# One core, gated cross-attention with a mixture of experts: the order of a weight split and a scatter on GpSimd, and a wait that is taken out

## The chip, the core and the metric

The kernel runs on one core of a Trainium2 chip. A core has a matrix engine (TensorE; PE in the profile, PEld its weight loads), three engines that work on rows of up to 128 partitions (VectorE or DVE, ScalarE or ACT, GpSimd or POOL), and SyncE (SP), which here only issues transfers. Each engine runs its own list of instructions in order; engines wait for each other at counting semaphores. The metric is the device time of one execution in microseconds. Before the change it was 1738.3 us, the median of three runs (1734.12 to 1741.03).

## The reference

For each of 32 batches, 112 rows `x` attend to 375 context rows and to themselves, with 8 heads of 64; then each row goes through 2 of 8 experts. Cut to what is computed:

```python
latents = layernorm(_layernorm(x), gamma_lat, beta_lat); media = layernorm(ctx_1024, gamma_media, beta_media)
kv = concat(media, latents * kv_gate)
q, k, v = latents @ Wq, kv @ Wk, kv @ Wv                  # 8 heads of 64
attn = softmax(where(valid, q * SCALE @ k.T, NEG_INF))
x = x + tanh(g_xattn) * ((attn @ v) @ Wout)
z = _layernorm(x)
bids = sigmoid(z @ conf_w.T + conf_b) * wealth            # 8 experts, the best 2 are taken
ffn_e = (silu(z @ gate_w[e].T) * (z @ up_w[e].T)) @ down_w[e].T
x = x + tanh(g_ffn) * sum(softmax(top_2(bids)) * ffn_e)
```

## The kernel before

There are two phases. The attention phase runs over the batches `b` = 0 to 31 in bodies; each engine has its own `body(b, p)` with `p = b % 2`. Bodies 0 and 1 are written out, bodies 2 to 27 are a loop over pairs (an even and an odd body), bodies 28 to 33 are written out again. A body has eight slots, one for each head `h`. TensorE computes the scores of the heads of batch b (`sims`), transposes the probabilities, multiplies them with the values, makes the projections of batch b+1 in pieces, transposes the rows of batch b+2, and finishes batch b-1 (heads, output projection, second norm). VectorE takes the masked maximum of each head's scores (`masked_max`, L834), makes the low halves of split numbers (L824, L840), and in odd bodies from 3 on the routing of two batches: `choose` (L900 to L925), `route_weights` (L937 to L944) in slot 6 and `route_place` (L951 to L959) in slot 7. In slot 6 of every body it also makes `z2`, the second norm of batch b-1 (`norm2`, L877), for which GpSimd has computed a reciprocal root (`rstd1`, L464 and L467).

The expert phase then runs over 63 tiles of routed rows. It needs the expert weights as two halves, a high and a low one. These are prepared during the attention phase, in 32 chunks, one for each batch: SyncE stages a chunk from `wffn` into `wr` (L317), GpSimd splits it (`split_weights`, L474 the high half as a copy, L477 the low half as a difference, both 128 x 1536), and SyncE stores the pair (L322) and stages the next chunk behind it. GpSimd's `scatter` (L491) writes the rows of two batches to their places by four indirect transfers, once VectorE has the row numbers (`slot_i`, L958).

The order of GpSimd's work is written out by hand in its `body`: mask of batch b+1 (L457), low half of the rows of batch b+2 (L450), root of batch b+3 (L436 to L444), root of the second norm (L464, L467), scatter, split. In bodies 30 and 31 the split comes first. SyncE's order is in `turn_of`: rows, mask, residual, then store of the split weights and the next staging load.

Of the kernel before, what the change touches and what calls it, by code (L numbers as in the profile page):

```python
# [15 lines left out]
B, S, D = 32, 112, 256  # L16
# [48 lines left out]
def build(nc, x, ctxt, mask, scal, lnw, wqkv, wout, confw, confbw, wffn, out):  # L65
# [4 lines left out]
    with ctx:  # L70
        def sem(name):
            return ctx.enter_context(nc.semaphore(name))
# [4 lines left out]
        def psum(name, shape, stack):  # L77
# [166 lines left out]
        s_bn1, s_mv1, s_rch1, s_rs1, s_z2, s_z2t, s_z2c, s_logit, s_lg = [sem(n) for n in (  # L244
            "s_bn1", "s_mv1", "s_rch1", "s_rs1", "s_z2", "s_z2t", "s_z2c", "s_logit", "s_lg")]
# [14 lines left out]
        def need(eng, semaphore, count):  # L260

            if not isinstance(count, int) or count > 0:
                eng.wait_ge(semaphore, count)

        def apart(eng):

            eng.sem_inc(s_carry, 1)

        def holds(b, lo, hi):

            return lo <= b <= hi if isinstance(b, int) else True
# [122 lines left out]
        def _(pool):  # L394
# [28 lines left out]
            def rstd(b):  # L423

                chain = [0]

                def link(ins):
                    chain[0] += 1
                    ins.then_inc(s_rch, 1)
                    pool.wait_ge(s_rch, b * 7 + chain[0])  # L430
                    apart(pool)

                pool.wait_ge(s_mv, b + 1)
                need(pool, s_z, b)
                apart(pool)
                link(nc.gpsimd.tensor_scalar(rs_t[:, :], mv[:, :, 1], EPS, None, ALU.add))  # L436
                link(nc.gpsimd.tensor_tensor(rs[:, :], rs_t[:, :], minus_half[:, :], ALU.pow))
                lat = rs[:, 3:4]
                link(nc.gpsimd.tensor_tensor(rs_t[:, 0:1], mv[:, 3, 1:2], lat, ALU.mult))
                link(nc.gpsimd.tensor_scalar(rs_t[:, 1:2], rs_t[:, 0:1], lat, EPS, ALU.mult, ALU.add))  # L440
                link(nc.gpsimd.tensor_tensor(rs_t[:, 2:3], rs_t[:, 1:2], minus_half[:, 0:1], ALU.pow))
                link(nc.gpsimd.tensor_tensor(lat, lat, rs_t[:, 2:3], ALU.mult))
                link(nc.gpsimd.tensor_tensor(shift[:, :], mv[:, :, 0], rs[:, :], ALU.mult))
                nc.gpsimd.tensor_scalar(shift[:, :], shift[:, :], -1.0, None, ALU.mult).then_inc(s_rstd, 1)  # L444

            def rows_lo(b, p):

                pool.wait_ge(s_zhi, b + 1)
                apart(pool)
                nc.gpsimd.tensor_tensor(zTs[p][:, 1, :, :], zT[:, :, :], zTs[p][:, 0, :, :].bitcast(F32), ALU.subtract).then_inc(s_zsplit, 1)  # L450

            def mask_bias(b, p):

                pool.wait_ge(s_mask[p], load_count(b, p, 16))
                need(pool, s_max, H * (b - 1))
                apart(pool)
                nc.gpsimd.tensor_scalar(madd[p][:, 0:SC].rearrange("q (j r) -> q j r", j=CJ),  # L457
                                        mraw[p][:, :].rearrange("q (r j) -> q j r", j=CJ),
                                        NEG, None, ALU.mult).then_inc(s_madd, 1)

            def rstd1(b):
                pool.wait_ge(s_mv1, b + 1)
                apart(pool)
                nc.gpsimd.tensor_scalar(rs1[:, 0:1], mv1[:, 1:2], EPS, None, ALU.add).then_inc(s_rch1, 1)  # L464
                pool.wait_ge(s_rch1, b + 1)
                apart(pool)
                nc.gpsimd.tensor_tensor(rs1[:, 1:2], rs1[:, 0:1], minus_half[0:S, 0:1], ALU.pow).then_inc(s_rs1, 1)  # L467

            def split_weights(b):

                pool.wait_ge(s_wst, 16 * (b + 1) if isinstance(b, int) else b * 16 + 16)
                need(pool, s_wput, b * 16)
                apart(pool)
                nc.gpsimd.tensor_copy(wparts[:, 0, :], wstage).then_inc(s_whi, 1)  # L474
                pool.wait_ge(s_whi, b + 1)
                apart(pool)
                nc.gpsimd.tensor_tensor(wparts[:, 1, :], wstage, wparts[:, 0, :].bitcast(F32), ALU.subtract).then_inc(s_wlo, 1)  # L477

            def scatter(pair):

                pool.wait_ge(s_slots, pair + 1)
                pool.wait_ge(s_zcopy, pair * 2 + 2)
                if isinstance(pair, int) and pair == PAIRS - 1:

                    pool.wait_ge(s_padw, 16 * E)
                    for t in range(AHEAD):
                        pool.wait_ge(s_xt[t], 16)
                apart(pool)
                for p in range(2):
                    for c in range(2):  # L490
                        pool.indirect_dma_start(xs[:, :], bass.IndirectOffsetOnAxis(ap=slot_i[:, c, p:p + 1], axis=0),  # L491
                                                zrow[:, p, c, :], None).then_inc(s_scat, 16)
# [5 lines left out]
            def load_tile(t, k):  # L498

                early = isinstance(t, int) and t < AHEAD  # L500
                row = pool.value_load(first_i[0:1, t:t + 1] if early else t_row_i[0:1, t:t + 1] if isinstance(t, int) else t_row_i[0:1, bass.ds(t, 1)],
                                      min_val=0, max_val=E * CAP)
                pool.dma_start(xt[k][:, :], xs[bass.ds(row, P), :]).then_inc(s_xt[k], 16)

            def body(b, p, j=None):
                if isinstance(b, int) and B - 2 <= b < B:
                    split_weights(b)
                if holds(b, 0, B - 2):
                    mask_bias(b + 1, 1 - p)
                if holds(b, 0, B - 3):  # L510
                    rows_lo(b + 2, p)
                if holds(b, 0, B - 4):
                    rstd(b + 3)
                if holds(b, 1, B):
                    rstd1(b - 1)
                if isinstance(b, int) and b == B:

                    pool.wait_ge(s_order, 1)
                    pool.wait_ge(s_padw, 16 * E)
                    pool.wait_ge(s_scat, 64 * (PAIRS - 1))  # L520
                    for t in range(AHEAD):
                        load_tile(t, t)
                if p == 1 and holds(b, 3, B + 1):
                    scatter((b - 3) // 2 if isinstance(b, int) else j - 1)
                if holds(b, 0, B - 3):
                    need(pool, s_z2, b)
                    split_weights(b)

            mask_bias(0, 0)
            rstd(0)  # L530
# [2 lines left out]
            rows_lo(1, 1)  # L533
            rstd(2)
            body(0, 0)
            body(1, 1)
            with pool.Fori(1, PAIRS - 2) as j:
                body(j * 2, 0, j)
                body(j * 2 + 1, 1, j)
# [924 lines left out]
```

## Time and profile before

| | |
|---|---|
| runs (median of 3) | 1738.3 us |
| profiled execution: time, span | 1738.3 us, 1736.7 us |
| PE busy | 1558.6 us, 90% |
| DVE busy | 948.8 us, 55% |
| ACT busy | 838.3 us, 48% |
| POOL busy | 613.7 us, 35% |
| mean granted clock of TensorE | 0.955 of full speed |
| POOL L477, 32 times | 111.2 us, 3474 ns each |
| POOL L474, 32 times | 47.0 us, 1470 ns each |
| POOL L491, 64 times | 62.5 us, 976 ns each |

The attention phase takes the first 1040 us or so, the expert phase the rest. Times of single instructions are given as start in us from the span's start and duration; "idle before, <- X" in brackets tells how long the engine had done nothing and whose work ended that. In the names, buffer numbers are left out: `z` is `z2` or the normed rows, `wparts` the two halves of a chunk, `madd` the mask, `pT` the transposed probabilities, `routed_rows` the buffer of the scatter.

### The profile page before, as it was taken

What the parts mean: (1) busy time and instruction counts of PE and PEld (TensorE: products, weight loads), DVE (VectorE), ACT (ScalarE), POOL (GpSimd) and SP (SyncE); (2) the same over time, 40 slices, a digit from 0 to 9 for tenths busy, and PEclk for the clock granted to TensorE, in tenths of its full rate; (3) what the DMA queues carried; (4) which work ended last, traced back from release to release, by engine and by line L of the source; (5) the groups of instructions that cost most, each with busy time, mean ns of one, the idle gap of its engine ahead of it and who ended that gap; (6) DMA issues with size and microseconds to landing.
All of it is one profiled execution on the core that took longest, in us unless ns stands there. A gap on an engine that the chain in (4) does not pass through costs nothing.

```text
span 1736.7 us, 39641 instructions
## 1 busy us (share of the span) xinstructions
PE 1558.6 (90%) x11946; PEld 1329.2 (77%) x11947; DVE 948.8 (55%) x2655; ACT 838.3 (48%) x1856; POOL 613.7 (35%) x663
## 2 busy tenths in 40 slices
PE   2799989989998998999999975999999999999955
PEld 1588778878877877877778764888888888888855
DVE  4477777677776777767777763323323223333311
ACT  1476667666666666665666642222323223232311
POOL 4244543544554354354455322122222222222211
PEclk9899999899999999999999976999999999999987
DMA  3133233422422333242242247831111583111173
GB/s 92 46 105 112 93 114 106 137 98 83 144 85 96 129 108 115 89 146 89 85 142 75 101 145 237 261 76 27 27 27 27 170 259 82 30 26 29 27 235 84
DMA packets 70908, 180.59 MB, mean 104 GB/s; under 512 B 11664, under 2 KB 33552, under 8 KB 70864
## 3 DMA queue, kind: packets, MB, share of 16 engines
q1 hardware_dynamic: 54464, 153.66, 26.5%
q0 software_dynamic: 15264, 24.25, 7.1%
q10 hardware_dynamic: 1136, 2.12, 0.4%
q8 instruction: 24, 0.39, 0.1%
q14 instruction: 20, 0.16, 0.0%
HBM read 106.91 MB, written 73.09 MB: 104 GB/s over the span
## 4 chain that ended last, share of the span: by engine, by line
PE 68%; DMA 9%; DVE 8%; issue 7%; ACT 3%; another core or an unknown queue 2%; POOL 2%; SPq 1%; DVEq 0%; POOLq 0%; ACTq 0%
PE fP L1185 21%; PE yP L1185 9%; PE gP L1185 9%; PE uP L1185 8%; DMA W<-split_experts 5%; PE simP L1233 4%; PE ptP L1243 4%; PE oP L1185 3%; PE aP L1371 3%; PE tP L1185 2%; DMA out<-ysb,xt 2%; PE fP L1201 1%; DMA xt<-routed_rows 1%; DMA mraw<-mask 1%
## 5 line engine op out<-in xcount | busy, mean ns | idle before, releaser
L1185 PE MATMUL fP<-zTs,ws 128*128 128x112 f32 (+1 forms) x1536 | 308.2, 353 | 27.7 <-DVE zT L811 27.3
L1185 PEld LDWEIGHTS fP<-zTs,ws 128*128 128x128 f32 x1536 | 242.5, 202 | 74.7 <-ACT zT L611 29.2
L1124 DVE TENSOR_TENSOR act_h<-uP,sg 128x512 f32<-128x512 f32 x126 | 87.2, 692 | 291.3 <-ACT sg L732 291.3
L1185 PE MATMUL gP<-W,xT 128*128 (+1 forms) x756 | 210.0, 414 | 35.4 <-issue 27.7
L732 ACT ACTIVATE sg<-gP 128x512 f32<-128x512 f32 x126 | 75.3, 598 | 292.2 <-PE uP L1185 292.2
L1185 PE MATMUL fP<-ws,zTs 128*122 128x512 f32 x768 | 207.6, 406 | 4.7 <-DVE kT L824 4.7
L1185 PEld LDWEIGHTS yP<-W,aT 128*128 128x128 f32 x1512 | 192.1, 194 | 10.1 <-issue 5.3
L1185 PE MATMUL yP<-W,aT 128*128 (+1 forms) x1512 | 194.0, 285 | 4.6 <-DVE aT L1128 4.6
L548 POOL DMA_INDIRECT out<-ysb,xt x63 | 100.6, 1596 | 275.5 <-ACT ysb L744 260.5
L1185 PE MATMUL uP<-W,xT 128*128 (+1 forms) x756 | 197.3, 397 | 0.0
L636 ACT ACTIVATE pr<-ms,nmax 112x488 f32<-112x488 f32 x256 | 179.7, 702 | 18.5 <-DVE nmax L834 18.5
L1185 PEld LDWEIGHTS gP<-W,xT 128*128 128x128 f32 x756 | 135.4, 192 | 61.6 <-issue 39.4
L834 DVE CUSTOM_DVE_ANT_0 ms<-simP,madd 112x488 f32<-112x488 f32 x256 | 169.1, 661 | 17.1 <-issue 7.8
L1128 DVE TENSOR_TENSOR aT<-aP,aT 128x512 fp32r<-128x512 f32 x126 | 86.5, 686 | 165.0 <-ACT aT L738 165.0
L840 DVE SCALAR_TENSOR_TENSOR pT<-ptP,pT 122x448 f16<-122x448 f32 x256 | 158.1, 618 | 28.5 <-ACT pT L643 24.7
L643 ACT ACTIVATE pT<-ptP 122x448 f16<-122x448 f32 x256 | 138.3, 540 | 68.0 <-PE ptP L1243 62.3
L1185 PEld LDWEIGHTS uP<-W,xT 128*128 128x128 f32 x756 | 145.3, 192 | 32.3
L1185 PEld LDWEIGHTS fP<-ws,zTs 128*122 128x122 f32 x768 | 133.1, 183 | 45.7 <-issue 12.2
L738 ACT ACTIVATE aT<-aP 128x512 fp32r<-128x512 f32 x126 | 75.1, 596 | 172.6 <-PE aP L1371 172.6
L1185 PE MATMUL oP<-v,pT 122*128 122x64 f16 x3072 | 135.8, 195 | 15.9 <-DVE ao L852 14.2
L1243 PE MATMUL ptP<-ident,pr 112*122 112x112 f32 x1024 | 147.1, 267 | 0.0
L1185 PEld LDWEIGHTS oP<-v,pT 122*128 122x128 f16 x3072 | 126.2, 99 | 22.1 <-issue 15.2
(196 smaller groups left out, 2396.4 us busy)
## 6 DMA issues: line engine op xcount, KB each, us to landing
split_experts<-wparts SPq DMA_DIRECT2D x32, 1536.0 KB, 6.6
W<-split_experts SPq DMA_DIRECT2D x64, 768.0 KB, 5.9
wr<-wffn SPq DMA_DIRECT2D x32, 768.0 KB, 8.0
xc<-ctxt SPq DMA_DIRECT2D x32, 375.0 KB
xt<-routed_rows POOLq DMA_DIRECT2D x63, 129.0 KB, 2.4
xl<-x SPq DMA_DIRECT2D x32, 112.0 KB
xres<-x SPq DMA_DIRECT2D x32, 112.0 KB, 7.9
out<-x SPq DMA_DIRECT2D x32, 112.0 KB, 1.9
```

The costliest lines, as they stand in the source:

```text
L548: pool.indirect_dma_start(out[:, :], bass.IndirectOffsetOnAxis(ap=xt[k][:, D:D + 1].bitcast(I32), axis=0), ysb[k % 2][:, :], None, compute ...
L636: nc.scalar.activation(pr[h % 2][:, :], ms[h % 2][:, :], ACT.Exp, bias=nmax[p][:, h:h + 1], scale=-1.0, accum_out=rsum[p][:, h:h + 1]).the ...
L643: nc.scalar.activation(pT[h % 2][:, 0, :, 0:S], ptP[h % 2][0:KR, :, 0:S], ACT.Copy, scale=P_TOP).then_inc(s_pthi, 1)
L732: nc.scalar.activation(sg[i][:, :], gP[i][:, :], ACT.Silu).then_inc(s_silu, 1)
L738: nc.scalar.activation(aT[q][i][:, 0, :, :], aP[i][:, :, :], ACT.Copy).then_inc(s_athi, 1)
L834: nc.vector.tensor_tensor_reduce(out=ms[h % 2][:, :], in0=simP[h % 2][0:S, 0:NK], in1=madd[p][:, :], scale=-SCALE, scalar=3.0e38, op0=ALU. ...
L840: nc.vector.scalar_tensor_tensor(out=pT[h % 2][:, 1, :, 0:S], in0=ptP[h % 2][0:KR, :, 0:S], scalar=P_TOP, in1=pT[h % 2][:, 0, :, 0:S], op0 ...
L1124: nc.vector.tensor_tensor(act_h[i][:, :], uP[i][:, :], sg[i][:, :], ALU.mult).then_inc(s_act, 1)
L1128: nc.vector.tensor_tensor(aT[q][i][:, 1, :, :], aP[i][:, :, :], aT[q][i][:, 0, :, :].bitcast(F32), ALU.subtract).then_inc(s_atlo, 1)
L1185: last = nc.tensor.matmul(o, lhs(k, a), rhs(k, c), start=n == 0, stop=n == len(todo) - 1)
L1233: last = nc.tensor.matmul(simP[i][0:S, 0:NK], qT[p][r, a, h // 2, :], kT[p][r, c, h // 2, :], start=t == 0, stop=t == len(PARTS) - 1)
L1243: last = nc.tensor.transpose(ptP[h % 2][0:KR, c, 0:S], pr[h % 2][:, c * KR:(c + 1) * KR], ident[0:S, 0:S])
```

## The change

In GpSimd's `body` the split of a chunk moves ahead of the scatter, and its wait for VectorE's `z2` of batch b-1 is taken out. What is computed stays the same.

```diff
                     for t in range(AHEAD):
                         load_tile(t, t)
+                if holds(b, 0, B - 3):
+                    split_weights(b)
                 if p == 1 and holds(b, 3, B + 1):
                     scatter((b - 3) // 2 if isinstance(b, int) else j - 1)
-                if holds(b, 0, B - 3):
-                    need(pool, s_z2, b)
-                    split_weights(b)
```

On GpSimd, in the loop's odd body (the end of it; `s_slots` tells of VectorE's row numbers, `s_z2` of norm2, `s_wst` of the staged chunk, `s_wput` of the last store):

```order
 L464 TENSOR_SCALAR rs<-mv 112x1 [waits s_mv1]
 L467 TENSOR_TENSOR rs<-rs,minus_half 112x1 [waits s_rch1]
+L471 ISA
+L474 CAST wparts<-wr 128x1536 [waits s_wst,s_wput]
+L477 TENSOR_TENSOR wparts<-wr,wparts 128x1536 [waits s_whi]
 L482 ISA [waits s_slots]
 L491 DMA routed_rows<-zrow,slot_i 30080x258 [waits s_zcopy]
 L491 DMA routed_rows<-zrow,slot_i 30080x258 x3
-L471 ISA [waits s_z2]
-L474 CAST wparts<-wr 128x1536 [waits s_wst,s_wput]
-L477 TENSOR_TENSOR wparts<-wr,wparts 128x1536 [waits s_whi]
```

The two instructions of the split now stand right behind the root of the second norm and ahead of the four indirect transfers. Bodies 3, 5, ... 29 have this form.

On GpSimd, in the loop's even body, which has no scatter:

```order
 L464 TENSOR_SCALAR rs<-mv 112x1 [waits s_mv1]
 L467 TENSOR_TENSOR rs<-rs,minus_half 112x1 [waits s_rch1]
-L471 ISA [waits s_z2]
+L471 ISA
 L474 CAST wparts<-wr 128x1536 [waits s_wst,s_wput]
```

The order stays; only the wait for norm2 is gone. Bodies 1, 2, 4, ... 28 have this form. The other engines' lists are unchanged.

## Rows read from the trace of the kernel before

**Rows 1.** The page, busy time: engine, us, share of the span, instructions.
```profile
PE 1558.6 (90%) x11946; PEld 1329.2 (77%) x11947; DVE 948.8 (55%) x2655; ACT 838.3 (48%) x1856; POOL 613.7 (35%) x663
```

**Rows 2.** Chain of waits from 525 to 565: start us, us, what.
```profile
525.90 2.87 PE fP L1185 x12
...
546.26 0.41 DVE z L877
...
547.60 0.24 DVE wt L942
...
548.87 0.92 PE simP L1233 x6
...
554.37 3.07 another core or an unknown queue
...
559.00 5.22 PE fP L1185 x12
```

**Rows 3.** Timeline of POOL, bodies 14 and 15: start us, us, engine, line.
```profile
517.42 1.47 POOL L474 CAST wparts<-wr 128x1536 fp32r<-128x1536 f32 x1 [1.11 <-DVE z L877]
...
545.53 0.56 POOL L467 TENSOR_TENSOR rs<-rs,minus_half 112x1 f32<-112x1 f32 x1 [0.18 <-POOL rs L464]
551.73 1.07 POOL L491 DMA_INDIRECT routed_rows<-zrow,slot_i  x1 [5.63 <-DVE slot_i L958]
...
556.55 1.48 POOL L474 CAST wparts<-wr 128x1536 fp32r<-128x1536 f32 x1
558.21 3.47 POOL L477 TENSOR_TENSOR wparts<-wr,wparts 128x1536 fp32r<-128x1536 f32 x1 [0.18 <-POOL wparts L474]
```

**Rows 4.** Timeline of DVE in the same odd body.
```profile
546.58 0.62 DVE L840 SCALAR_TENSOR_TENSOR pT<-ptP,pT 122x448 f16<-122x448 f32 x1
547.11 0.16 DVE L937 TENSOR_SCALAR w<-gexp 112x2 f32<-112x2 f32 x1
...
547.86 0.16 DVE L944 TENSOR_TENSOR wt<-wt,gexp 112x2 f32<-112x2 f32 x1
...
549.87 0.17 DVE L951 TENSOR_TENSOR tmp<-oh,slot 112x16 f32<-112x16 f32 x1
...
550.59 0.17 DVE L958 CAST slot_i<-slot_c 112x4 int32<-112x4 f32 x1
```

**Rows 5.** Timelines at 1019, and line L900: ns min/median/max.
```profile
1019.34 3.44 POOL L477 TENSOR_TENSOR wparts<-wr,wparts 128x1536 fp32r<-128x1536 f32 x1 [0.18 <-POOL wparts L474]
...
1019.95 2.85 DVE L900 TENSOR_SCALAR tmp<-ex 112x16 f32<-112x16 f32 x1
...
L900 DVE TENSOR_SCALAR tmp<-ex x16: 119/123/2854, 157.3 to 1058.6; 112x16 f32<-112x16 f32 x16
```

**Rows 6.** Timelines at 528, and line L907.
```profile
527.64 2.80 POOL L450 TENSOR_TENSOR zTs<-zT,zTs 128x1200 fp32r<-128x1200 f32 x1 [3.80 <-ACT zTs L617]
...
529.98 0.49 DVE L907 TENSOR_TENSOR bids<-bids,confb 112x16 f32<-112x16 f32 x1
...
L907 DVE TENSOR_TENSOR bids<-bids,confb x16: 174/488/540, 160.2 to 1059.1; 112x16 f32<-112x16 f32 x16
```

**Rows 7.** Line L834, all its instructions.
```profile
L834 DVE CUSTOM_DVE_ANT_0 ms<-simP,madd x256: 652/656/668, 65.8 to 1040.9; 112x488 f32<-112x488 f32 x128
```

**Rows 8.** Timelines of DVE and PE in the even body.
```profile
516.74 0.40 DVE L877 TENSOR_SCALAR z<-x,mv,rs 112x256 f32<-112x256 f32 x1
...
517.60 0.66 DVE L834 CUSTOM_DVE_ANT_0 ms<-simP,madd 112x488 f32<-112x488 f32 x1
...
518.55 0.92 PE L1233 MATMUL simP<-kT,qT 64*112 64x488 f32 x6
```

**Rows 9.** A stretch: length, busy us (instructions) by engine, granted clock, DMA.
```profile
559.00:562.40 3.40, 3.40 (x9) 2.79 (x10) 1.69 (x6) 2.46 (x5) 3.31 (x2) 0.50 0.00 0
```

**Rows 10.** Body 30 on DVE and POOL; staging load on the page.
```profile
1010.55 0.41 DVE L877 TENSOR_SCALAR z<-x,mv,rs 112x256 f32<-112x256 f32 x1 [3.62 <-POOL rs L467]
...
1003.04 1.47 POOL L474 CAST wparts<-wr 128x1536 fp32r<-128x1536 f32 x1 [8.87 <-DMA wr<-wffn]
...
wr<-wffn SPq DMA_DIRECT2D x32, 768.0 KB, 8.0
```

## The prediction

> **What bounds the kernel now.** I read five views in this order: busy time by engine, the chain of waits across one pair of bodies, the timelines of GpSimd and VectorE over the same stretch, the durations by line, and the end of the attention phase. TensorE is busy 90% of the span [rows 1], so time is lost only where TensorE has to wait, and the change touches GpSimd, which is busy 35%. The question is therefore who, on the way to TensorE, is disturbed by GpSimd's weight split. The chain of waits shows where TensorE hangs on VectorE: in an odd body it runs through VectorE from 546.26 to 548.8 (norm2, the routing weights, the masked maximum) and returns to TensorE with the scores of the next head at 548.87 [rows 2]. All of that is at the head of the line: whatever VectorE loses between 546.3 and 548.8, TensorE loses. A second hole follows, 3.07 us from 554.37, while GpSimd issues its four scatters [rows 2, 3]; its start follows the scatter, and the scatter waits for VectorE's slot numbers.
>
> **What the split occupies.** A split is a copy of 1.48 us and a subtraction of 3.47 us with 0.18 us between them, both reading and writing on-chip memory, together 5.1 us [rows 3]. In an odd body it now runs from 556.55, after the scatter. In an even body it waits for norm2 and starts at 517.42, having waited 1.11 us, so GpSimd was free at 516.31 [rows 3].
>
> **What the change moves, odd bodies with a scatter** (bodies 3, 5, ... 29, 14 of them). GpSimd is through with the square root at 546.09 (545.53 + 0.56) [rows 3]; the staged weights, requested right behind the split before it and landed 8.0 us later [rows 10], have long been there. So the copy runs about 546.15 to 547.65 and the subtraction 547.8 to 551.3. The scatter needs the slot numbers, ready at 550.76 [rows 4], so on GpSimd itself nothing gets late: 551.3 is before the 551.73 at which the scatter starts now.
>
> The cost is on VectorE. Exactly in that stretch it has instructions whose operands all lie in on-chip memory: norm2 (L877), the weight steps L937 to L944, later L951 to L959 [rows 4]. The trace shows what such an instruction does beside GpSimd's subtraction: L900, a tensor_scalar of 0.12 us (14 times), took 2.85 us once, beginning at 1019.95 inside a subtraction of 1019.34 to 1022.78, and it ended with it [rows 5]. A two-input L907 beginning inside GpSimd's L450 ended just after that one too: 529.98 + 0.49 against 527.64 + 2.80, where it takes 0.17 free of it [rows 6]. L834, which reads its large operand from the accumulator memory, takes 652 to 668 ns everywhere, beside a subtraction or not [rows 7]. So the hazard is not GpSimd being busy as such, but these operands.
>
> The Trainium skill, page "SBUF — State Buffer", section "Who interferes with whom", says that VectorE and GpSimd share one pair of ports as an exclusive lock, taken by copies, casts and tensor_scalar in a two-port mode, and that two inputs in SBUF contend with a GpSimd instruction that reads SBUF. By that rule the sum would be the one below, for the copy as much as for the subtraction; the two rows agree with it.
>
> Step by step, for the body at 546: (1) norm2, ready at 546.26, meets the copy, which began about 0.1 us before it, and ends near 547.7 instead of 546.67: 1.0 us. (2) L840 reads accumulator memory like L834 and runs its 0.62 us [rows 4], to about 548.2. (3) L937 then meets the subtraction and ends with it at 551.3 instead of 547.27: 4.0 us in all. (4) From there the order is as before, 1.54 us to the end of the masked maximum, so TensorE's scores start at 552.9 instead of 548.87. I take 4.0 us. If the copy blocks nothing, L937 to L942 get through and L944 or L951 is the one caught: 3.4 us (551.3 against 547.9) or, if only L951 (549.87) is, 1.4 us. The slot numbers move with VectorE, so the scatter and the hole behind it move along and cost the same again.
>
> **Even bodies and body 1** (15). Without the wait on norm2 the copy starts at 516.35 instead of 517.42; norm2, which VectorE reaches at 516.74 [rows 8], is caught until 517.85 and ends about 0.9 us late. Then the masked maximum at 517.60 is 0.9 late, and TensorE needs its end (518.26) at 518.55 [rows 8]: 0.3 us of slack and some more behind the values product, so 0.5 us is left. Ends 0 (the copy does not block) and 0.9. During the subtraction these bodies have no instruction of the exposed kind.
>
> **Clock.** After the hole at 556.5 the granted clock of 559.0 to 562.4 is 0.50, the 1.2 GHz level [rows 9], and 12 products take 5.22 us that take 2.87 in the even body: 2.35 us [rows 2]. A new idle time of 4 us on TensorE may bring a second such stretch. It would lie between 553 and the scatter's hole, where TensorE is ahead and waits anyway, so I take 0.5 us per pair, ends 0 and 2.35.
>
> **The last bodies.** In body 30 VectorE waits 3.62 us for the reciprocal root [rows 10], because GpSimd stands behind a copy that waited 8.87 us for staged weights, whose request left only after the late split of body 29 [rows 10]. With that split 10 us earlier this wait goes, and the 4.0 us of body 29 fill the room. Next in line is the same product order as before; net 0, ends -4 and +3. What SyncE issues behind the split (store of the split weights, next staging load, the rows and mask of later batches) moves 10 us earlier in odd bodies, onto a quiet stretch, and each has at least half a body before its reader.
>
> **Sum**, against the profiled execution (1738.3 us, span 1736.7, equal to the median of the runs): 13 odd bodies x 4.0 = 52, 15 x 0.5 = 7.5, clock 13 x 0.5 = 6.5, end 0: +66, 1804 us.
>
> **Rivals.** (A) The forecast, 1804. (B) VectorE's small weight steps slip into the gap between copy and subtraction and only L951 is caught: 13 x 1.4 + 15 x 0.3 = 23, 1761 us. For it: the gap of 0.18 us exists and the timings lie within 0.2 us; against: six instructions in a row would have to pass. (C) GpSimd is the one that waits, or instructions of two elements are not caught: 1738, within 4. For it: no row shows one that small beside a subtraction; against: L900 has 16 elements and lost as much as a large one would, and the copy is issued ahead of norm2. The Trainium skill, in the same section, says that issue order decides who blocks; if VectorE always came first, the sum would be this one, but in the row of L900 GpSimd was first, as after its square root here. (D) It gets faster: the hole behind the scatter ends 0.9 us after GpSimd's copy begins (556.55, hole to 557.44) [rows 2, 3]. If it is the copy that prolongs it, then without a copy there 13 x 0.9 = 12 us come back, with the 3.6 us in body 30 15 us: 1723. It decides only if the blocking costs below 1.1 us per odd body; against it, the hole opens long before the copy. (E) Every new idle time drops the clock and nothing absorbs it, 13 x 2.35 instead of 6.5, and the even bodies pay 0.9: 52 + 31 + 14 = 97, 1835 us.
>
> **Numbers.** A 0.75, B 0.12, C 0.05, D 0.03, E 0.05. The forecast's own range (odd 3.4 to 4.5, even 0 to 0.9, clock 0 to 1.2) is 44 to 88 us more: 1782 to 1826. The 8-in-10 range takes B in and stops short of E: 1757 to 1828. A measurement tells about 0.5% (9 us) from no change: slower 0.92, same 0.05, faster 0.03.
>
> **What would show it.** In the profile after: GpSimd's copy and subtraction right behind L467 in odd bodies; L937 (now 0.16 us [rows 4]) or L939 to L944 at some 3 us; L877 at about 1.4 us instead of 0.41 in all bodies; TensorE waiting on the masked maximum about 4 us once per pair; L834 and L840 unchanged; the hole behind the scatter still 3 us; VectorE's 3.62 us in body 30 gone. Wrong would be: L937 to L959 at their old durations (then C or D), long durations only at L951 (B), or a copy that leaves L877 at 0.41 (then 15 x 0.5 and 1 us of step 1 go).

## The result and the profile after

The changed kernel takes 1824.6 us (median of 4 runs, 1820.87 to 1826.12) where the kernel before took 1738.35 beside it (1734.12 to 1741.03): a ratio of 1.0495, interval 1.0469 to 1.0522. It is 86 us slower. The forecast was 1804, with a range of 1757 to 1828. Lines from 530 on have a number one lower in the changed kernel (L937 is L936, L877 is L876).

The page of the changed kernel, busy time:

```profile
PE 1618.4 (89%) x11946; PEld 1378.0 (76%) x11947; DVE 1015.1 (56%) x2655; ACT 844.4 (46%) x1856; POOL 611.8 (34%) x663
```

The same counts as in [rows 1]. VectorE is busy 66 us more, TensorE 60 us more, and GpSimd, whose work was moved, 2 us less. Nothing was added: work takes longer.

Changed kernel, timelines of bodies 14 and 15 (start us, us, engine, line; in brackets the idle time before), GpSimd, then VectorE, TensorE and ScalarE of the same odd body, and last the norm of the even body:

```profile
584.03 0.56 POOL L467 TENSOR_TENSOR rs<-rs,minus_half 112x1 f32<-112x1 f32 x1 [0.18 <-POOL rs L464]
584.55 1.47 POOL L474 CAST wparts<-wr 128x1536 fp32r<-128x1536 f32 x1
586.20 3.42 POOL L477 TENSOR_TENSOR wparts<-wr,wparts 128x1536 fp32r<-128x1536 f32 x1 [0.18 <-POOL wparts L474]
594.10 1.07 POOL L491 DMA_INDIRECT routed_rows<-zrow,slot_i  x1 [4.47 <-DVE slot_i L957]
...
584.76 1.40 DVE L876 TENSOR_SCALAR z<-x,mv,rs 112x256 f32<-112x256 f32 x1
586.09 0.61 DVE L839 SCALAR_TENSOR_TENSOR pT<-ptP,pT 122x448 f16<-122x448 f32 x1
586.62 3.03 DVE L936 TENSOR_SCALAR w<-gexp 112x2 f32<-112x2 f32 x1
590.23 0.16 DVE L943 TENSOR_TENSOR wt<-wt,gexp 112x2 f32<-112x2 f32 x1
590.52 0.67 DVE L833 CUSTOM_DVE_ANT_0 ms<-simP,madd 112x488 f32<-112x488 f32 x1
...
586.22 0.41 PE L1271 MATMUL tP<-ident,z 112*128 112x112 f32 x2 [0.54 <-DVE z L876]
...
591.25 1.56 PE L1232 MATMUL simP<-kT,qT 64*112 64x488 f32 x6 [3.88 <-DVE nmax L833]
592.74 5.37 PE L1184 MATMUL fP<-zTs,ws 128*128 128x112 f32 x24
...
601.17 1.47 ACT L610 ACTIVATE zT<-fP,lnv 128x375 f32<-128x375 f32 x2 [0.95 <-PE fP L1201]
```

Read from the top. The copy starts 0.2 us before norm2, and norm2 ends (586.16) just behind the copy (586.02): 1.40 us instead of 0.40. L839 reads accumulator memory and takes its usual 0.61. L936, on two elements per row, starts 0.4 us after the subtraction and ends with it, at 589.65: 3.03 us where [rows 4] has 0.16. From there on everything has its usual length, but TensorE's next scores have waited 3.88 us. These are the scores that need the masked maximum of slot 7, which stands behind the weight steps. Over the whole run this is one line among the waits:

```profile
PE simP L1232 <- DVE nmax L833: 54.4, 14, 4.0
```

It reads 54.4 us in 14 waits, the longest 4.0 us: one for each odd body with a scatter. In the kernel before, the same line of that view:

```profile
PE simP L1233 <- DVE nmax L834: 10.5, 14, 0.8
```

So some 0.8 of the 3.88 us were waited there before as well, and the change makes that wait 3.1 us longer. What the change adds to the body is read over a longer way: from the start of norm2 to the scores it takes 6.49 us (584.76 to 591.25) where [rows 2] has 2.61 (546.26 to 548.87). That is 3.88 us more, and it is what VectorE lost, 1.00 in norm2 and 2.87 in L936; TensorE spends 0.54 of it waiting for norm2 itself, at 586.22. That this delay is as long as the wait is chance.

The lines L876 and L936 by duration (ns, min/median/max) say the same for all bodies: norm2 has 1.40 in odd bodies with a scatter and 1.14 in even ones, and is free of it in body 30 and later.

```profile
L876 DVE TENSOR_SCALAR z<-x,mv,rs x32: 404/1140/1403, 118.7 to 1142.9; 112x256 f32<-112x256 f32 x32
...
L936 DVE TENSOR_SCALAR w<-gexp x16: 160/3030/3033, 178.3 to 1151.3; 112x2 f32<-112x2 f32 x16
```

**The clock.** Changed kernel, stretches (length; busy us of PE, PEld, DVE, ACT, POOL; granted clock; DMA): one whole pair of bodies, and its part at half clock.

```profile
551.80:620.10 68.30, 62.50 (x521) 52.29 (x519) 50.67 (x143) 40.93 (x94) 29.08 (x32) 0.90 0.30 98
...
591.00:604.60 13.60, 13.35 (x80) 11.86 (x80) 6.92 (x27) 6.10 (x14) 5.12 (x5) 0.50 0.78 256
```

Two pairs of the kernel before, the first with a short stretch at half clock, the second without:

```profile
576.90:638.70 61.80, 57.40 (x521) 48.32 (x519) 45.85 (x143) 40.52 (x94) 29.21 (x32) 0.97 0.32 109
483.20:543.60 60.40, 55.97 (x519) 46.96 (x518) 45.71 (x142) 40.28 (x93) 29.25 (x32) 1.00 0.33 111
```

After each wait of 3.9 us the granted clock is 0.50, the 1.2 GHz level, for 13.6 us; the 24 products at 592.74 take 5.37 us, at full clock 2.89. In the kernel before, of the 13 pairs of the loop six had 3.4 us of it, two 6.8, two 10.2 and three none.

**The account.** From the start of body 4 to that of body 26 (11 pairs, by the start of the residual sum, L864 before and L863 after) a pair takes 61.94 us before and 68.20 after. Of the 68.20, 60.46 is a pair of before at full clock, 3.88 the delay by VectorE in the odd body, 0.54 the even body (30.31 instead of 29.77 in body 14; the mean of before is 29.80), and 3.3 are left for the clock; before they were 1.5. So the change adds 3.88 + 0.54 + 1.84 = 6.26 a pair. Up to body 28 the trace of after is 82.8 us behind: 13 x 3.88 + 14 x 0.54 + 13 x 1.84 = 82, and 0.9 are left over: the changed kernel is 0.6 ahead at body 2, and the last pair of the loop (bodies 26 and 27) loses 9.0 us instead of 6.3, since this one had no stretch at half clock before. From body 28 on 3.2 are added, 0.5 of them in even body 28, and the expert phase starts 86.0 us late and costs nothing more.

### The profile page after: what moved, and what is told of

It is laid out like the page before. It is cut to its first block, busy times and chain, and to the rows that moved or that the text cites. A ratio compares the mean times of both kernels' runs of the same rounds, so it can differ in the third digit from the quotient of the medians.

```text
span 1821.2 us, 39638 instructions
## 1 busy us (share of the span) xinstructions
PE 1618.4 (89%) x11946; PEld 1378.0 (76%) x11947; DVE 1015.1 (56%) x2655; ACT 844.4 (46%) x1856; POOL 611.8 (34%) x663
## 4 chain that ended last, share of the span: by engine, by line
PE 68%; DVE 11%; DMA 7%; issue 7%; ACT 4%; POOL 1%; SPq 1%; DVEq 0%; POOLq 0%; ACTq 0%
PE fP L1184 19%; PE yP L1184 9%; PE gP L1184 8%; PE uP L1184 8%; PE simP L1232 5%; PE ptP L1242 4%; DMA W<-split_experts 3%; PE oP L1184 3%; PE aP L1370 2%; PE tP L1184 2%; DVE w L936 2%; DVE z L876 2%; DMA out<-ysb,xt 2%; PE fP L1200 2%; DMA xt<-routed_rows 1%
## 5 line engine op out<-in xcount | busy, mean ns | idle before, releaser
L1184 PE MATMUL fP<-zTs,ws 128*128 128x112 f32 (+1 forms) x1536 | 324.5, 369 | 1.0 <-DVE zT L810 0.9
L1184 PEld LDWEIGHTS fP<-zTs,ws 128*128 128x128 f32 x1536 | 261.7, 222 | 51.8 <-issue 31.1
L1232 PE MATMUL simP<-kT,qT 64*112 64x488 f32 x768 | 135.5, 463 | 55.0 <-DVE nmax L833 54.4
L839 DVE SCALAR_TENSOR_TENSOR pT<-ptP,pT 122x448 f16<-122x448 f32 x256 | 157.9, 617 | 31.1 <-ACT pT L642 22.6
L1184 PE MATMUL oP<-v,pT 122*128 122x64 f16 x3072 | 142.8, 199 | 15.5 <-DVE ao L851 13.8
L1242 PE MATMUL ptP<-ident,pr 112*122 112x112 f32 x1024 | 154.6, 277 | 0.0
```

The lines of the kernel that those rows point to most:

```text
L839: nc.vector.scalar_tensor_tensor(out=pT[h % 2][:, 1, :, 0:S], in0=ptP[h % 2][0:KR, :, 0:S], scalar=P_TOP, in1=pT[h % 2][:, 0, :, 0:S], op0 ...
L1184: last = nc.tensor.matmul(o, lhs(k, a), rhs(k, c), start=n == 0, stop=n == len(todo) - 1)
L1232: last = nc.tensor.matmul(simP[i][0:S, 0:NK], qT[p][r, a, h // 2, :], kT[p][r, c, h // 2, :], start=t == 0, stop=t == len(PARTS) - 1)
L1242: last = nc.tensor.transpose(ptP[h % 2][0:KR, c, 0:S], pr[h % 2][:, c * KR:(c + 1) * KR], ident[0:S, 0:S])
```

## The experiments

My theory after the result: (a) an instruction of VectorE with its operands in on-chip memory stands still until GpSimd's running instruction of the split ends; (b) TensorE loses that time because the weight steps L937 to L944 stand ahead of slot 7's maximum; (c) the idle time costs a stretch at half clock on top. Rivals were that the wait taken out is what hurts, that (c) follows from something else than the idle time, and that the hole behind the scatter plays a part. In two of the experiments it did, as I had not thought.

### The two edits apart

The wait alone:

```diff
                 if holds(b, 0, B - 3):
-                    need(pool, s_z2, b)
                     split_weights(b)
```

> Only the wait on norm2 is taken out, the scatter stays ahead of the split. Theory L (port lock: an on-chip-only VectorE instruction that meets GpSimd's copy or subtraction waits for its end): in odd bodies with a scatter nothing changes; in bodies 1, 2, 4, ... 28 norm2 (L877) takes about 1.1 us instead of 0.41 and the body is 0.54 us longer: 15 x 0.54 = 8, so 1746 us (1742 to 1751). Rival T (the moved transfers and GpSimd's order are what costs, not the lock): the order is as before, so 1738 within 3.

Measured: 1749.4 us, ratio 1.0054 (1.0037 to 1.0071). The duration of norm2 in it (ns, min/median/max) has two groups, 0.40 in odd bodies, where the split still stands behind the scatter, and 1.14 in even ones:

```profile
L876 DVE TENSOR_SCALAR z<-x,mv,rs x32: 403/414/1146, 119.0 to 1066.0; 112x256 f32<-112x256 f32 x32
```

The order alone (split ahead of the scatter, wait for norm2 kept):

> Only the order is changed: split ahead of the scatter, the wait on norm2 kept. Theory L: norm2 is not caught (0.41 us everywhere), but the copy then meets L937 and the subtraction meets L942 or L944, and both end with it; per odd body VectorE still loses 3.5 to 4 us and the clock drops as after the change. 1824.6 less the 8 of the even bodies: 1816 us (1808 to 1822). Rival T: as the whole change, since all transfers move the same, 1820 to 1825. Rival W (the removed wait is what costs): 1738 to 1750.

Measured: 1825.6 us, ratio 1.0494 (1.0473 to 1.0515), as slow as the whole change and above my range. Its odd body, GpSimd and VectorE:

```profile
586.97 1.46 POOL L474 CAST wparts<-wr 128x1536 fp32r<-128x1536 f32 x1 [0.85 <-DVE z L877]
588.62 3.42 POOL L477 TENSOR_TENSOR wparts<-wr,wparts 128x1536 fp32r<-128x1536 f32 x1 [0.18 <-POOL wparts L474]
...
587.14 1.32 DVE L937 TENSOR_SCALAR w<-gexp 112x2 f32<-112x2 f32 x1
588.50 0.18 DVE L939 TENSOR_TENSOR slot<-tmp,regoff_b 112x16 f32<-112x16 f32 x1
588.78 3.28 DVE L942 TENSOR_SCALAR wt<-w,gates 112x2 f32<-112x2 f32 x1
```

With the wait the copy starts behind norm2, which goes free; so two of the small weight steps are caught instead, one by the copy and one by the subtraction, 4.2 us in all. The two in between, from 588.50 on, got into the gap of 0.18 us that rival B counted on, but not all of them. The odd body costs more than with the whole change, the even one nothing, and they come to nearly the same. Nearly all of the loss is the order; the wait, taken out by itself, costs 9.5 us.

### How long the lock is

Half the subtraction in odd bodies with a scatter (n is 768 of 1536 columns there; the low halves of the others are left out), and then 8 columns (cut to the line that changes):

```diff
-nc.gpsimd.tensor_tensor(wparts[:, 1, :], wstage, wparts[:, 0, :]...
+nc.gpsimd.tensor_tensor(wparts[:, 1, 0:n], wstage[:, 0:n], wparts[:, 0, 0:n]...
```

> The whole change, but in the odd bodies with a scatter GpSimd's subtraction covers 768 of the 1536 columns (the low half of those chunks is left out for the rest): about 1.75 us instead of 3.42. Theory L: L936 ends with the subtraction, so it takes about 1.35 us instead of 3.03, TensorE waits about 2.2 us instead of 3.88, and 14 x 1.67 = 23 us go, with up to 13 x 1.9 us more if the clock's low stretch shortens: 1778 to 1802. A lock that doesn't scale with the subtraction's length, or another cause in its place (the order of the transfers, the store of the split): above 1815.

Measured: 1786.8 us, ratio 1.0266 (1.0229 to 1.0304); L936 takes 1.41 us instead of 3.03, and 10.2 us of most pairs are still at half clock.

> The whole change, but in odd bodies with a scatter the subtraction covers 8 of 1536 columns (the low halves of the rest are not computed), so only the copy is left to catch norm2. Theory (loss = locks + clock that follows the length of the idle time): norm2 at 1.40 us, L936 at 0.16 us, 13 x 1.0 + 7.5 = 20 us and little clock: 1750 to 1766. Rival (the clock falls for 13.7 us a pair whenever the order of the loop is shifted, whatever the lock's length): 1780 or more. Rival (the subtraction is the only thing that hurts): 1738 to 1746.

Measured: 1754.6 us, ratio 1.0090 (1.0060 to 1.0119). GpSimd and VectorE in its odd body:

```profile
556.70 1.47 POOL L474 CAST wparts<-wr 128x1536 fp32r<-128x1536 f32 x1
558.34 0.21 POOL L477 TENSOR_TENSOR wparts<-wr,wparts 128x8 fp32r<-128x8 f32 x1 [0.18 <-POOL wparts L474]
...
556.91 1.39 DVE L876 TENSOR_SCALAR z<-x,mv,rs 112x256 f32<-112x256 f32 x1
558.76 0.15 DVE L936 TENSOR_SCALAR w<-gexp 112x2 f32<-112x2 f32 x1
```

L936 has its 0.15 us back and norm2 keeps its 1.39: the two locks are separate, one by each instruction of GpSimd. From 8 columns to half to all, the time over before is 0.9, 2.7 and 5.0%; it follows the length of the lock, and the clock is bought with it, since with 8 columns the stretches at half clock are 3.4 us again in nine of the 13 pairs of the loop, and 10.2 in three. That refutes the rival that any shift of the loop costs the clock.

### The clock by itself

14 products of TensorE whose results nobody reads, at the end of slot 7 of odd bodies. They wait for the maximum of slot 6, which frees their target, and so run while TensorE would otherwise wait for the maximum of slot 7:

```diff
+WARM = 14
...
+if h == 7 and p == 1 and holds(b, 3, B - 3):
+    pe.wait_ge(s_max, b * H + 7)
+    for n in range(WARM):
+        nc.tensor.matmul(simP[0][:, 0:NK], ws[:, 0, 0, 0:P], ws[:, 0, 0, 0:NK], start=True, stop=True)
```

On the changed kernel:

> The whole change, and in odd bodies 3 to 29 TensorE makes 14 more products (128 x 128 by 488 columns, into simP0, whose values nobody reads before the real scores overwrite them) at the end of slot 7, where it otherwise waits 3.88 us for the masked maximum. About 14 x 0.24 = 3.4 us, so they fit into the wait. If the second part of the loss is the clock: the granted clock stays at 1.0 through the pair or falls for 3.4 us instead of 13.7, and 13 x 1.5 to 1.9 us come back: about 1802 us (1798 to 1810). If it is not the clock but the wait's own after-effects (ScalarE and VectorE idle too): 1824 or a little above.

Measured: 1783.6 us, ratio 1.0250 (1.0228 to 1.0272), 14 us below my range: more comes back than the 1.5 to 1.9 us a pair that I had counted. TensorE, and ScalarE behind the scatter:

```profile
574.09 3.38 PE L1323 MATMUL simP<-ws 128*128 128x488 f32 x14
...
586.75 1.22 ACT L611 ACTIVATE zT<-fP,lnv 128x375 f32<-128x375 f32 x2 [3.07 <-remote]
```

A whole pair of it (columns as above):

```profile
568.60:633.50 64.90, 59.73 (x534) 49.37 (x532) 50.44 (x142) 40.55 (x93) 29.14 (x32) 1.00 0.31 104
```

At full clock a pair takes 64.9 us, which is 60.46 + 3.88 + 0.54 to the tenth: the lock is whole, and the clock's share of the changed kernel is the other 3.3. Another thing shows: the hole behind the scatter is back at 3.07 us. In the changed kernel it was 0.95 (601.17 above), because TensorE at half clock came later to the place. So the low clock cost some 5.4 us a pair, and the hole took 2.1 of them. The timelines agree: from the late scores to the next ones TensorE needs 12.0 us in the changed kernel (591.25 to 603.26) and needed 6.5 before (548.87 to 555.37).

On the kernel before:

> The kernel before with 14 further products of TensorE (results unused) in slot 7 of the odd bodies, as they stood in the experiment on the whole change. It prices what the clock costs the kernel before. Pairs at full clock take 60.46 us, the mean pair 62.0: if the products keep the clock up and fit into idle time, 13 x 1.5 = 20 us less, 1719. If there is no idle time for them there (14 products at some 0.12 us, 1.7 us a pair) the gain and the cost cancel: 1735 to 1745. With it, the clock's share of the change is the difference between the changed kernel with and without them (41 us) less what is gained here.

Measured: 1725.3 us, ratio 0.9918 (0.9888 to 0.9949), between my two answers. A pair of it:

```profile
508.80:569.70 60.90, 59.07 (x535) 49.40 (x533) 45.71 (x143) 40.25 (x94) 29.29 (x32) 1.00 0.33 110
```

With and without these products the changed kernel differs by 41.0 us, the kernel before by 16.6 (medians): of the 86 us about 24 are the clock, and 13 x 1.84 is 24. With them in both, about 58 us remain for the lock. These two are rough by some us, for in the kernel before the products are not free: they take 3.38 us where TensorE had 0.8 of idle time, what follows comes later and uses up the hole behind the scatter, and a pair at full clock takes 60.90 us instead of 60.46.

### Who stands behind the caught instruction

The whole change, and the weight steps moved from slot 6 to slot 7 on VectorE, behind slot 7's maximum:

```diff
-                        if h == 6:
-                            route_weights(pair_)
                         if h == 7:
+                            route_weights(pair_)
                             route_place(pair_)
```

> The whole change, and VectorE's five weight steps (L937 to L944 of before) moved from slot 6 to slot 7, right ahead of route_place, so that the masked maximum of slot 7 no longer stands behind one that meets the subtraction. Same work, same order on GpSimd and SyncE. Theory L: TensorE's 3.88 us wait on the masked maximum goes; L876 still takes 1.4 us; the weight steps meet the last 1 to 1.5 us of the subtraction and push slot 0 of the next body by 1 to 2 us. 1738 + 8 + 14 x (0.7 + 1.5) = 1777 us (1760 to 1788), and the low clock is at most half as long per pair. Rival T: 1820 to 1825, since VectorE does the same work and the transfers are where the change put them.

Measured: 1706.9 us, ratio 0.9809 (0.9788 to 0.9831). I had missed by 70 us, and it is faster than before. The same edit without the change, and with only the order changed:

> The kernel before, with VectorE's weight steps in slot 7 instead of slot 6; GpSimd's order and wait as before. It tells what of the gain of the whole change with the same move (1706.9) belongs to that move alone. Theory H (the hole behind the scatter is where TensorE's signals are held from 1.4 to 5.7 us after the scatter's start, so it matters what TensorE has signalled by then): the masked maximum of slot 7 comes 0.9 us earlier and the scatter no earlier, so the transposes of the rows come nearer to the scatter's start but mostly still inside the hold: the hole shrinks by up to 1 us, 1720 to 1735. Theory S (the early split with the move is what gains, because the scatter starts later): within 5 us of 1740.

Measured: 1708.5 us, ratio 0.9817 (0.9780 to 0.9855), also faster than either of my answers.

> Split ahead of the scatter, the wait on norm2 kept, and the weight steps in slot 7. Theory L (port lock): norm2 back to 0.41 us in all bodies, which is worth 15 x 0.54 = 8 us and about 1 us of VectorE in each odd body; against it the subtraction ends 0.6 us later and the weight steps wait 2.8 us for it instead of 1.36, so slot 0 of the next body is 0.6 us later. 1695 to 1706. If the removed wait was harmless beside the rest: 1707 and above.

Measured: 1725.2 us, ratio 0.9912 (0.9878 to 0.9945), 19 us above my range; the removed wait had helped here. VectorE, GpSimd and ScalarE in the odd body of the first of the three:

```profile
539.66 1.36 DVE L936 TENSOR_SCALAR w<-gexp 112x2 f32<-112x2 f32 x1
...
537.52 3.47 POOL L477 TENSOR_TENSOR wparts<-wr,wparts 128x1536 fp32r<-128x1536 f32 x1 [0.18 <-POOL wparts L474]
543.76 1.07 POOL L491 DMA_INDIRECT routed_rows<-zrow,slot_i  x1 [2.77 <-DVE slot_i L957]
...
545.26 1.22 ACT L610 ACTIVATE zT<-fP,lnv 128x375 f32<-128x375 f32 x2 [0.19 <-PE fP L1200]
```

And of the third:

```profile
547.19 2.71 DVE L937 TENSOR_SCALAR w<-gexp 112x2 f32<-112x2 f32 x1
...
553.48 0.51 PE L1200 MATMUL fP<-ident,z 125*128 125x125 f32 x3 [2.75 <-DVE qT L824]
```

Three things follow. First, the change costs nothing measurable in sum once no weight step stands ahead of slot 7's maximum (0.9809 against 0.9817): L936 is still caught, but TensorE already has its scores and works on, and its wait of 3.88 us is gone. That shows step (b) directly, and it settles the rival of the expectation that the moved transfers are what costs, since they are moved here too. The zero is a balance: the even bodies still take 0.51 us more (30.30 instead of 29.80), and the odd ones 0.47 less (29.36 instead of 29.83). Second, the weight steps cost the kernel before 1.8% where they stood; that was there to be had without the change. Third, being caught can still hurt in slot 7: where the wait delays the split, the weight step is caught for 2.71 us, q's low half behind it is late, and TensorE waits 2.75 us for that. What my expectation missed is the hole behind the scatter. It is some 3.1 us before, 0.19 in the first of these kernels, and 2.29 in the second, on ScalarE, with TensorE's own wait behind it:

```profile
542.97 1.22 ACT L611 ACTIVATE zT<-fP,lnv 128x375 f32<-128x375 f32 x2 [2.29 <-remote]
...
544.51 2.89 PE L1184 MATMUL fP<-zTs,ws 128*128 128x488 f32 x12 [1.68 <-ACT zT L611]
```

In the first it has moved to VectorE, which waits about 2 us for scores, until 6.0 us after the scatter's start, and TensorE does not wait behind that:

```profile
DVE ms L833 <- remote: 23.7, 12, 2.1
```

### Where the scatter falls

The order turned round in another way: the wait for norm2 stays, and the split goes between the row numbers' arrival and the scatter (`routed` is an odd body with a scatter; cut).

```diff
                 if holds(b, 0, B - 3):
                     need(pool, s_z2, b)
+                    if routed:
+                        pool.wait_ge(s_slots, pair + 1)
                     split_weights(b)
+                if routed:
+                    scatter(pair)
```

> The kernel before, wait on norm2 kept, with the split ahead of the scatter but only once VectorE's row numbers are there, that is behind L937 to L959. Theory L: the split meets no exposed instruction, so no stretched ones anywhere, and that alone costs nothing: 1740. The scatter starts 5.1 us later, and the hold of TensorE's signals with it, into the first K projections of the next body. If it then falls beside a long product: the hole of 3.1 us goes and the low clock with it, 1695 to 1725; if it meets the pieces' handshake, the hole only moves: 1735 to 1750. Rival P (a split ahead of the scatter costs wherever it is): above 1800.

Measured: 1701.0 us, ratio 0.9775 (0.9742 to 0.9808). On VectorE no instruction is caught, since the weight steps and norm2 are over when the copy starts. With the weight steps in slot 7 as well:

> Order of before, split between the row numbers and the scatter, wait for norm2 kept, and besides the weight steps moved from slot 6 to slot 7. Theory (the hole behind the scatter is one cost, and each of the two edits takes it away in its own manner): the hole is already 0.00 us with the split ahead of the scatter, so moving the weight steps adds only what they cost in front of the slot 6 maximum, at most the 1.3 us of L937 to L944 in 13 bodies: 1685 to 1703. Rival (the two gains are of different things and add, 38 + 31 us): 1670. Rival (the weight steps in slot 7 make the row numbers and so the split later, and the small waits behind the scatter grow): over 1703.

Measured: 1691.2 us, ratio 0.9721 (0.9689 to 0.9752), the fastest kernel of this study; the two gains overlap, as expected, and the rival that adds them is out by 21 us. (The maximum that the expectation calls slot 6's is that of slot 7, and its hole of 0.00 us is the one ahead of the rows of batch b+2 alone.) GpSimd, ScalarE and TensorE in its odd body:

```profile
536.12 3.48 POOL L477 TENSOR_TENSOR wparts<-wr,wparts 128x1536 fp32r<-128x1536 f32 x1 [0.18 <-POOL wparts L474]
539.77 1.07 POOL L491 DMA_INDIRECT routed_rows<-zrow,slot_i  x1 [0.17 <-DVE nmax L838]
...
536.59 1.22 ACT L615 ACTIVATE zT<-fP,lnv 128x375 f32<-128x375 f32 x2 [0.17 <-PE fP L1205]
545.53 0.58 ACT L633 ACTIVATE kT<-fP 128x488 fp32r<-128x488 f32 x1 [2.40 <-remote]
...
544.90 0.51 PE L1188 MATMUL oP<-v,pT 122*128 122x64 f16 x12 [0.97 <-DVE ao L856]
```

The hole has not vanished, it has moved. ScalarE here waits 2.40 us, again for something that the profile calls remote, until 545.53, and that is 5.76 us after the first scatter; before it was 557.46 after 551.73, 5.73 us. But the rows of batch b+2, for which VectorE, ScalarE and TensorE all waited in a row, are through before the scatter starts (536.59), and what is held now is a piece with work beside it: TensorE waits 0.97 us instead of 2.53.

### The last bodies

The whole change in all bodies but 29, which keeps the order of before:

```diff
+last = isinstance(b, int) and b == B - 3
-if holds(b, 0, B - 3):
+if holds(b, 0, B - 3) and not last:
     split_weights(b)
 ...scatter...
+if last:
+    need(pool, s_z2, b)
+    split_weights(b)
```

> The whole change except body 29, which keeps the order of before (scatter, then wait, then split). It reads the end of the attention phase by itself. The prediction took the end at 0; the trace of the changed kernel gives 63.10 us from the normed rows of batch 29 to those of batch 31 where before has 60.27, so by the trace 2.8 us come back: 1822, with VectorE's wait of about 3.6 us for the root in body 30 there again. If 0 was right: 1825 and the same 63.1 us. Both are within what the time can tell; the trace decides.

Measured: 1821.9 us, ratio 1.0480 (1.0451 to 1.0511), within the noise of both answers; the trace decides. From the residual sum of batch 28 to that of batch 31 it takes 77.1 us, the kernel before 77.0 and the changed kernel 80.6. Stretches of the changed kernel, body 29 with the head of 30, then 30 with the head of 31:

```profile
1059.80:1097.00 37.20, 32.67 (x247) 27.15 (x245) 23.64 (x58) 16.07 (x39) 15.64 (x11) 0.82 0.34 125
1097.00:1122.90 25.90, 20.38 (x214) 16.82 (x212) 19.81 (x66) 13.69 (x37) 5.72 (x4) 0.87 0.28 101
```

The same stretches before:

```profile
976.30:1003.90 27.60, 26.45 (x246) 21.92 (x244) 19.61 (x58) 15.93 (x39) 10.50 (x9) 1.00 0.33 112
1003.90:1036.60 32.70, 23.83 (x214) 19.25 (x212) 21.30 (x67) 13.79 (x37) 10.98 (x7) 0.73 0.35 128
```

Body 29 pays 9.6 us, body 30 gives back 6.8. The 9.6 are 3.9 of lock and 5.7 of clock (1.00 before, 0.82 after), the full price, since at the head of body 30 no rows of a later batch are transposed and there is no hole to take part of it. The 6.8 are the wait of 3.62 us [rows 10], which is gone as forecast, and 3.2 that I put down to the clock that the wait had cost (0.73 before, 0.87 after); no run separates them.

## Why the prediction held, and where it did not

**Odd bodies: 13 x 4.0, measured 13 x 3.88.** The chain of four steps happened one by one: norm2 held by the copy (1.0 us, 584.76 to 586.16), L840 free, L937 caught to the end of the subtraction (3.03 us), then the old order. That the sign to look for, a wait of about 4 us, came out so well is chance: 0.77 of it was there before, and 0.54 of the delay shows ahead of it, at norm2's rows. The Trainium skill, page "SBUF — State Buffer", section "Who interferes with whom", has it that VectorE in a two-port mode contends with GpSimd, and that whoever issues first keeps the shared pair of ports for its whole instruction while the other stands still: that agrees with L936, which began 0.4 us after the subtraction and ended with it, 14 times, and with L942 in the run of the order alone, 14 times too. The one thing that no row before showed, that two elements are enough to be caught, is shown now.

**Even bodies and body 1: 15 x 0.5, measured 0.54 each.** norm2 1.14 us instead of 0.40, of which 0.2 go into slack. The run with the wait alone has this by itself: 9.5 us against 7.5 by the sum.

**Clock: 13 x 0.5, measured 13 x 1.84. This is the step that failed.** The mechanism was named, its size was not right: 24 us instead of 6.5, above my upper bound of 1.2 for the forecast's own range. I had put the stretch at half clock "between 553 and the scatter's hole, where TensorE is ahead and waits anyway". It lasted 13.6 us, began with the late scores, ran past the hole and used most of it up (3.10 to 0.95 us); so the hole did not "cost the same again", as step (4) has it. [rows 9] had misled me: its 3.4 us are half of a stretch of 6.8, from 558.3 to 565.1 at 0.50. The loss at half clock was 5.4 us, and the hole is the idle time behind it; that it could take up no more than its 3.07 us was to be read from [rows 2].

**The last bodies: 0, measured +3.2, at my bound of +3.** Of it 0.5 is even body 28. The wait in body 30 went as said (norm2 at 1099.92 without a wait), but that the lock of body 29 "fills the room" left out the clock on both sides: by what is left over, 5.7 paid and 3.2 given back.

**The sum.** 66 forecast; +17.4 for the clock, +3.2 for the end, -1.6 for the odd bodies, and 1.0 for the even ones and what is left over: 86, the measured difference. The total was within the range, 20 us over the forecast, and 17 of the 20 are clock.

**The rivals.** B (only L951 caught, 1761): no; the weight steps are caught in every one of the 14 bodies. C (GpSimd is the one that waits, or two elements are not caught, 1738): no; the subtraction takes 3.42 us after and 3.47 before. D (the copy prolongs the hole, 1723): no; with the 14 products the hole was 3.07 us although the mask, and no copy, stood behind the scatter. Yet its thought that the hole could shrink was the useful one: the hole depends on what TensorE has finished when the scatter starts. E (the clock falls each time, nothing absorbs it, 1835): 10 us off, nearer than the forecast; the low clock comes each time, as it says, the hole takes part of it, and the even bodies paid 0.54, not 0.9. I gave it 0.05, which was too little.

## What to carry to other kernels

Before moving a long GpSimd instruction on on-chip memory, list what VectorE has in that stretch with operands there: each such instruction, however small, can end with GpSimd's, and what counts is what stands behind it, not what it does. Price a new idle time of TensorE with its clock as well, and see how much idle time lies behind it to take that up: here 3.9 us of waiting cost 1.8 to 5.7 us more. Keep small steps out of the place ahead of an instruction that TensorE waits for (1.8% here), and start GpSimd's indirect transfers when TensorE's results that others wait for are already handed over (with the two together 1691 us instead of 1742, with the later transfers alone 1701 instead of 1740).

## What the runs showed of the hardware that I had not expected

While GpSimd issues its four indirect transfers, engines that wait for TensorE's results go on late. Kernel before, ScalarE and TensorE in body 15, then GpSimd and ScalarE in body 29; last, GpSimd's scatter in the kernel before with the weight steps in slot 7:

```profile
557.46 1.22 ACT L611 ACTIVATE zT<-fP,lnv 128x375 f32<-128x375 f32 x2 [3.10 <-remote]
...
559.00 5.22 PE L1185 MATMUL fP<-zTs,ws 128*128 128x488 f32 x12 [2.53 <-DVE zT L811]
...
984.22 1.06 POOL L491 DMA_INDIRECT routed_rows<-zrow,slot_i  x1 [5.45 <-DVE slot_i L958]
...
989.14 0.54 ACT L643 ACTIVATE pT<-ptP 122x448 f16<-122x448 f32 x1 [2.19 <-remote]
...
539.36 1.07 POOL L491 DMA_INDIRECT routed_rows<-zrow,slot_i  x1 [6.18 <-DVE slot_i L958]
```

In body 15 ScalarE waits 3.10 us, until 5.73 us after the scatter's start [rows 3], for products that TensorE had ended 2.8 us before (554.64); this wait comes 11 times, 31.5 us in all. In the fastest kernel the release is at 5.76 us. It is not always so: in body 29 the release is at 4.9 us, and costs TensorE nothing, and in the kernel with the weight steps in slot 7 and the order of before it is at 3.6 us (542.97 after 539.36). That the issue of the transfers holds TensorE's signals is my reading of when they come; no run issued the scatter by another engine or left it out, so the cause stays open. That its price depends on where the scatter falls is shown: ScalarE waits 3.1, 2.3 or 2.4 us, and TensorE 2.53, 1.68 or 0.97.
